# Finding the row maximum of the second attention: one comparison in three as a difference, relu and an add-and-maximum

### What does this kernel compute?

```python
attn = jnp.einsum('bqd,bkd->bqk', q, k)
rel_h = jnp.einsum('bhwc,hkc->bhwk', r_q, Rh)
rel_w = jnp.einsum('bhwc,wkc->bhwk', r_q, Rw)
attn = (attn.reshape(B * nh, H, W, H, W) + rel_h[:, :, :, :, None] + rel_w[:, :, :, None, :]).reshape(B * nh, N, N)
attn = jax.nn.softmax(attn, axis=-1)
out = jnp.einsum('bqk,bkd->bqd', attn, v)
```

### What was edited?

Keys 1536 to 1919 (the fifth of six pieces of a row) are replaced, in the copy of the keys that the maxima use, by their difference from keys 1920 to 2303, the sixth piece. The constant rows of that copy are changed on the host's side; GpSimd subtracts the 32 channel rows once in each stage. In one step of three (a "round") the fifth piece's matmul thus gives s5 - s6. ScalarE writes relu(s5 - s6) to SBUF, and one VectorE instruction adds it to s6 and takes the maximum along the row. The bank of the difference is free when ScalarE has read it. In a round the difference's matmul stands between the step's two blocks of scores, in the other steps behind both. VectorE takes three of a unit's nine low halves (steps 1, 4 and 7) in place of two, the ring of exponentials has four slots in place of three, and the values are multiplied three steps behind the scores in place of two.

```diff
-    RING = 3
-    LAG = 2
+    RING = 4
+    LAG = 3
-    OF_DVE = (3, 7)
+    OF_DVE = (1, 4, 7)
...
+    rival_m = strip_m.copy()
+    rival_m[:, RIVALS] -= strip_m[:, RIVALS.stop:RIVALS.stop + PIECE]
...
+                elif before % 2 == 0 and is_round(before // 2):
+                    if due(rounds(g - (j < 2), before // 2)):
+                        pe.wait_ge(lead_ready, rounds(g - (j < 2), before // 2))
                 elif due(g * UNIT_PIECES + j - 1):
                     pe.wait_ge(bank_read, g * UNIT_PIECES + j - 1)
...
+                    scores_of(n, b, k, 0)
+                    if later and is_round(later[1]):
+                        max_piece(later[0], side, later[1], 0)
+                    scores_of(n, b, k, 1)
+                    if later and not is_round(later[1]):
                         max_piece(later[0], side, later[1], 0)
...
+                nc.scalar.activation(lead[:, done % 2, :], max_acc[:, piece_bank(g, u, j), 0:PIECE],
+                                     ACT.Relu).then_inc(lead_ready, 1)
...
+                if is_round(m):
+                    done = rounds(g, m)
+                    dve.wait_ge(lead_ready, done)
+                    dve.wait_ge(bank_filled, g * UNIT_PIECES + first + 2)
+                    nc.vector.tensor_tensor_reduce(
+                        out=winner[:, done % 2, :], in0=max_acc[:, piece_bank(g, u, first + 1), 0:PIECE],
+                        in1=lead[:, done % 2, :], scale=1.0, scalar=LOWEST, op0=ALU.add, op1=ALU.max,
+                        accum_out=part_max[:, u % 2, first // PIECES, PARTS - 1:PARTS]).then_inc(bank_read, 2)
...
+                pool.wait_ge(max_in[b], (h + 1) * MAX)
+                ours = k_m[0:D, b, RIVALS]
+                nc.gpsimd.tensor_tensor(ours, ours, k_m[0:D, b, RIVALS.stop:RIVALS.stop + PIECE],
+                                        ALU.subtract).then_inc(rivals_ready, 1)
```

More of the change, by code:

```diff
@@ L36 @@
 PIECES = TOK // PIECE
+RIVALS = slice(TOK - 2 * PIECE, TOK - PIECE)
+LOWEST = -3.0e38
 QT = UNIT // 128
@@ L123, in shape_constants @@
         "one_a0": one_a * big, "one_a1": one_a, "one_b0": one_b * big + ones_row,
-        "one_b1": one_b + ones_row, "one_m0": one_m * big, "one_m1": strip_m,
+        "one_b1": one_b + ones_row, "one_m0": one_m * big, "one_m1": rival_m,
         "mask_a": mask_a, "mask_b": mask_b, "mask_m": mask_m, "share": share, "spread": spread,
@@ L1406, in attention_full @@
     UNIT_PIECES = STEP_PIECES * PAIRS
+    ROUNDS = PIECES // 2
+    PARTS = PIECES - 1
     AHEAD = PAIRS + 3
     ROW_STEP = 7
+    RIVALS_STEP = 4 * PAIRS - 5
     UNITS = STAGES * NA
@@ L1420, in attention_full @@
     prob_low = ctx.enter_context(nc.sbuf_tensor("fprob_low", [128, RING, SLOT], F16))
-    part_max = ctx.enter_context(nc.sbuf_tensor("fpart_max", [128, 2, QT, PIECES], F32))
+    part_max = ctx.enter_context(nc.sbuf_tensor("fpart_max", [128, 2, QT, PARTS], F32))
+    lead = ctx.enter_context(nc.sbuf_tensor("flead", [128, 2, PIECE], F32))
+    winner = ctx.enter_context(nc.sbuf_tensor("fwinner", [128, 2, PIECE], BF16))
     neg_max = ctx.enter_context(nc.sbuf_tensor("fneg_max", [128, QT, 128], F16))
@@ L1445, in attention_full @@
     bank_read = sem("fbank_read")
+    rivals_ready = sem("frivals_ready")
+    lead_ready = sem("flead_ready")
     neg_clear = sem("fneg_clear")
@@ L1475, in piece_bank, with is_round, rounds @@
         return (u + j + (1 if j < 2 else 0)) % 2
+    def is_round(m):
+        return m % ROUNDS == ROUNDS - 1
+    def rounds(g, m):
+        return g * QT + m % PAIRS // ROUNDS + 1
     def row_of(n, k):
@@ L1577, in max_piece @@
                 behind_row = not (isinstance(g, int) and g == 0)
+                before = j - 2 if j >= 2 else j + UNIT_PIECES - 2
                 if behind_row and j == 3:
@@ L1600, in row_of_max, with scores_of @@
                 last.then_inc(row_ready, 1)
-            def scores_of(n, b, p):
+            def scores_of(n, b, p, j):
                 a, k = p // PAIRS, p % PAIRS
[L1605 to L1616, removed]
+                if j == 0:
+                    if k == 0:
+                        pe.wait_ge(row_copied, n * NA + a + 1)
+                    if due(n * STEPS + p - 1):
+                        pe.wait_ge(prob_ready, n * STEPS + p - 1)
+                tile = 2 * k + j
+                bank = scores[:, 2 * (p % 2) + j, 0:UNIT]
+                nc.tensor.matmul(bank, k_a[:, b, tile * 128:(tile + 1) * 128],
+                                 q_a[:, b, tile // NA, a * UNIT:(a + 1) * UNIT], start=True, stop=False)
+                last = nc.tensor.matmul(bank, k_b[:, tile % NA], q_b[:, b, a * UNIT:(a + 1) * UNIT],
+                                        start=False, stop=True)
+                if j == 1:
+                    last.then_inc(score_ready, 1)
             def weighted(n, b, p):
@@ L1630, in weighted @@
                     nc.tensor.matmul(out_acc[:, a % 2, 0:QT * VW], ident[:, :], zeros[:, :], start=True, stop=False)
-                high = prob[:, p % RING, :].bitcast(BF16)[:, 1::2]
-                low = prob_low[:, p % RING, :]
+                high = prob[:, (n * STEPS + p) % RING, :].bitcast(BF16)[:, 1::2]
+                low = prob_low[:, (n * STEPS + p) % RING, :]
                 for j in range(2):
@@ L1644, in _ @@
             pe.wait_ge(max_in[0], MAX)
+            pe.wait_ge(rivals_ready, 1)
             for m in range(AHEAD):
@@ L1657, in stage @@
                         row_of_max(*coming)
-                    scores_of(n, b, k)
                     if k + AHEAD == STEPS and not is_last(n):
                         pe.wait_ge(max_in[1 - b], (h + 1 + b) * MAX)
+                        pe.wait_ge(rivals_ready, n + 2)
                     later = ahead(n, k)
                     side = b if k + AHEAD < STEPS else 1 - b
-                    if later:
+                    scores_of(n, b, k, 0)
[3 more added lines that the diff above has]
+                    if later and not is_round(later[1]):
                         max_piece(later[0], side, later[1], 0)
@@ L1706, in _, with leads @@
             nc.scalar.activation(warm[:, :], ident[0:1, 0:1], ACT.Exp)
-            place_row(0, 0, 0)
+            def leads(n, m):
+                u = m // PAIRS
+                g = n * NA + u
+                j = 2 * (m % PAIRS)
+                done = rounds(g, m)
+                act.wait_ge(bank_filled, g * UNIT_PIECES + j + 1)
+                if due(done - 2):
+                    act.wait_ge(bank_read, (done - 3) // QT * UNIT_PIECES + ((done - 3) % QT + 1) * PIECES)
+                nc.scalar.activation(lead[:, done % 2, :], max_acc[:, piece_bank(g, u, j), 0:PIECE],
+                                     ACT.Relu).then_inc(lead_ready, 1)
+            for m in range(AHEAD):
+                if m - AHEAD + PAIRS == ROW_STEP:
+                    place_row(0, 0, 0)
+                if is_round(m):
+                    leads(0, m)
             def exps(n, k):
@@ L1713, in exps @@
                     act.wait_ge(prob_used, free)
-                nc.scalar.activation(prob[:, k % RING, :].rearrange("p (j n) -> p j n", j=2),
+                nc.scalar.activation(prob[:, (n * STEPS + k) % RING, :].rearrange("p (j n) -> p j n", j=2),
                                      scores[:, 2 * (k % 2):2 * (k % 2) + 2, 0:UNIT], ACT.Exp).then_inc(prob_ready, 1)
@@ L1722, in stage @@
                         place_row(*coming, b if coming[1] else 1 - b)
+                    later = ahead(n, k)
+                    if later and is_round(later[1]):
+                        leads(*later)
                     exps(n, k)
@@ L1745, in low_part @@
             engine.wait_ge(prob_ready, n * STEPS + k + 1)
-            engine.tensor_tensor(prob_low[:, k % RING, :], prob[:, k % RING, :],
-                                 prob[:, k % RING, :].bitcast(BF16)[:, 1::2], ALU.subtract).then_inc(done, 1)
+            slot = (n * STEPS + k) % RING
+            engine.tensor_tensor(prob_low[:, slot, :], prob[:, slot, :],
+                                 prob[:, slot, :].bitcast(BF16)[:, 1::2], ALU.subtract).then_inc(done, 1)
         @block.vector
@@ L1754, in maxima @@
                 g = n * NA + u
[L1755 to L1758, removed]
+                first = m % PAIRS * STEP_PIECES
+                if is_round(m):
+                    done = rounds(g, m)
+                    dve.wait_ge(lead_ready, done)
[4 more added lines that the diff above has]
+                        accum_out=part_max[:, u % 2, first // PIECES, PARTS - 1:PARTS]).then_inc(bank_read, 2)
+                else:
+                    for j in range(first, first + STEP_PIECES):
+                        dve.wait_ge(bank_filled, g * UNIT_PIECES + j + 1)
+                        nc.vector.reduce_max(part_max[:, u % 2, j // PIECES, j % PIECES:j % PIECES + 1],
+                                             max_acc[:, piece_bank(g, u, j), 0:PIECE],
```

(12 more changed lines are left out.)

### What does the profiler show before the change?

One profiled execution on the slowest core, in us unless ns is written; L12 is line 12 of the kernel. 1 busy time (PEld: TensorE's weight loads), 2 busy tenths in 40 slices (PEclk: granted clock), 3 DMA queues, 4 the chain that ended last, 5 costly groups with the idle time before them and its releaser, 6 DMA issues. The chain is left out here.

```text
span 3220.3 us, 82906 instructions
## 1 busy us (share of the span) xinstructions
PE 2905.4 (90%) x34200; PEld 1874.4 (58%) x34200; DVE 2476.7 (77%) x5171; ACT 1861.9 (58%) x3434; POOL 1902.8 (59%) x1561
## 2 busy tenths in 40 slices
PE   4996999997579885999999999999999999999977
PEld 2453677774335442666666666666666666666644
DVE  6754888885666534888888888888888888888854
ACT  3333676664344432666666666666666666666655
POOL 3452555552110123777777777777777777777762
PEclk9896999998789986999999999999999999999989
DMA  3326555555437658322222222222222233332115
GB/s 142 155 89 147 135 135 141 142 140 192 143 108 215 195 131 203 63 51 52 51 52 52 51 51 51 51 52 52 51 51 51 52 61 59 58 59 54 21 42 147
DMA packets 219836, 301.91 MB, mean 94 GB/s; under 512 B 134394, under 2 KB 172884, under 8 KB 213972
## 3 DMA queue, kind: packets, MB, share of 16 engines
q1 hardware_dynamic: 219460, 296.62, 37.7%
HBM read 196.56 MB, written 92.64 MB: 90 GB/s over the span
## 5 line engine op out<-in xcount | busy, mean ns | idle before, releaser
L1746 POOL TENSOR_TENSOR fprob_low<-fprob 128x768 f16<-128x768 f32 x1008 | 1449.2, 1468 | 445.2 <-ACT fprob L1714 445.2
L1757 DVE TENSOR_REDUCE fpart_max<-fmax_acc 128x1 f32<-128x384 f32 x2592 | 1354.0, 556 | 252.0 <-PE fmax_acc L1585 235.9
L1714 ACT ACTIVATE fprob<-fscores 128x768 f32<-128x768 f32 x1296 | 1049.3, 810 | 592.5 <-PE fscores L1614 592.4
L1585 PE MATMUL fmax_acc<-fk_m,fq_m 128*128 128x384 f16 x2592 | 847.8, 327 | 32.6 <-DMA fident<-in_ident 27.6
L1612 PE MATMUL fscores<-fq_a,fk_a 128*128 128x384 f16 x2592 | 843.0, 325 | 10.6 <-DMA fk_m<-in_one_m 10.6
L1614 PE MATMUL fscores<-fq_b,fk_b 97*128 97x384 f16 x2592 | 846.9, 327 | 0.0
L1638 PE MATMUL fout_acc<-fv,fprob 128*128 128x65 f16 x7776 | 609.4, 191 | 2.5 <-POOL fprob_low L1746 2.1
L1639 PE MATMUL fout_acc<-fv,fprob_low 128*128 128x33 f16 x7776 | 593.8, 179 | 0.0
L1638 PEld LDWEIGHTS fout_acc<-fv,fprob 128*128 128x128 bf16 x7776 | 541.6, 97 | 76.5 <-POOL fprob_low L1746 5.2
L1639 PEld LDWEIGHTS fout_acc<-fv,fprob_low 128*128 128x128 f16 x7776 | 485.6, 96 | 72.5
L1131 POOL TENSOR_TENSOR prob_low<-prob 128x242 f16<-128x242 f32 (+2 forms) x360 | 250.0, 717 | 254.7 <-ACT prob L1089 252.9
(11 more groups left out here) (134 smaller groups left out, 3980.5 us busy)
## 6 DMA issues: line engine op xcount, KB each, us to landing
q_a<-q_hi SPq DMA_DIRECT2D x48, 432.0 KB, 5.7
fq_a<-q_hi SPq DMA_DIRECT2D x48, 432.0 KB, 7.6
q_a<-q_lo SPq DMA_DIRECT2D x24, 432.0 KB, 7.5
row_bias<-bias_slot SPq DMA_DIRECT2D x24, 432.0 KB, 6.8
col_bias<-bias_slot SPq DMA_DIRECT2D x72, 144.0 KB, 4.7
fq_a<-q_lo SPq DMA_DIRECT2D x24, 432.0 KB, 8.6
fq_a<-col_bias SPq DMA_DIRECT2D x24, 432.0 KB, 16.8
fq_b<-row_bias SPq DMA_DIRECT2D x24, 432.0 KB, 5.8
```

Of the source, the lines that this page charges most:

```text
L1585: nc.tensor.matmul(max_acc[:, piece_bank(g, u, j), 0:PIECE], q_m[:, b, tile * 128:(tile + 1) * 128], k_m[:, b, piece * PIECE:(piece + 1) * ...
L1714: nc.scalar.activation(prob[:, k % RING, :].rearrange("p (j n) -> p j n", j=2), scores[:, 2 * (k % 2):2 * (k % 2) + 2, 0:UNIT], ACT.Exp).t ...
L1746: engine.tensor_tensor(prob_low[:, k % RING, :], prob[:, k % RING, :], prob[:, k % RING, :].bitcast(BF16)[:, 1::2], ALU.subtract).then_inc ...
L1757: nc.vector.reduce_max(part_max[:, u % 2, j // PIECES, j % PIECES:j % PIECES + 1], max_acc[:, piece_bank(g, u, j), 0:PIECE], axis=AX.X).th ...
```

### What were the times without the change?

| | us |
|---|---|
| time, median of 3 runs | 3226.82 (3225.55 to 3229.48) |
| profiled execution, its own time | 3222.15 |
| its span | 3220.3 |
| TensorE busy, matmuls | 2905.4 (90%) |
| VectorE busy | 2476.7 (77%) |
| ScalarE busy | 1861.9 (58%) |
| GpSimd busy | 1902.8 (59%) |

### What did the forecast say?

It took TensorE to set the second attention's pace, 12.88 us a unit with some loss to VectorE's late banks; ending two waits, 0.38 us x 144 units = 55 us, gave 3172 us, 3148 to 3200 at 8 in 10.

### Did it help?

Faster: a run takes 1.5% less time than it did.

The changed kernel takes 3176.35 us (3171.55 to 3181.22, 4 runs) against 3226.78 us before: a ratio of 0.9846 with a 95% interval of 0.9835 to 0.9858, or 50.4 us less. The prediction was 3172 us, 3148 to 3200. The profiled execution has a span of 3172.2 us.

What follows compares the result with a forecast made beforehand.

Steps and rivals of the forecast that it cites:

- the place of VectorE's work: Second attention: low half and add-and-maximum take about 1.6 us in a round for 2.0; next two steps 1.04 against 1.32.
- The sum forecast for VectorE: Second attention's loop: VectorE's work for a unit falls by only 0.0 to 0.4 us.
- its own terms: VectorE, per unit: six reductions of 0.52 us go; three add-and-maximums of 0.6 to 0.75 and a 0.95 us low half come.
- two waits of 0.18 to 0.2 us: Second attention, weight loads behind VectorE's low halves: both waits a unit should end, 0.38 us x 144 units = 55 us.
- the add-and-maximum at 0.6 to 0.75 us: VectorE in a round: about 0.58 us scaled from the low half's 1.23 ns a column, 0.6 to 0.75 with writing the maximum.
- The way to a slower kernel that it priced: Add-and-maximum at half rate, 1.3 us: VectorE's unit 13.7 us, 0.8 above 12.88, kernel near 3340 us; slower given 0.08.
- The wait at the row of the maximum: Second attention, the step with the row of the maximum: this wait was expected to stay; no separate size given.
- The longer lag: Values three steps behind the scores: covers the delay from the relu's ScalarE work beside the exponentials; no size given.
- The third low half: VectorE, second attention: one more low half a unit, counted as 0.95 us added.

### Why was the prediction right?

The main cause of the 50 us is that VectorE's low half (its subtraction that makes the low half of an exponential) no longer delays the bank of the next piece of the maximum. Before, a low half of 0.95 us in front of two reductions of 0.52 us made the weight load of that piece wait 0.40 us and the step take 1.50 us in place of 1.32, twice in a unit of nine steps. Now every low half of VectorE shares its step with one add-and-maximum of 0.64 us, such waits are of 0.2 us, and a step with one takes 1.32 us. A unit went from 12.89 to 12.52 us, and the two steps of 1.50 us are all that changed in it. The same kernel with the longer lag and the third low half but with plain reductions took 3273.26 us; with the difference, relu and add-and-maximum 3176.35 us. Half of these 97 us are such waits, the other half a step with the row of the maximum that is late without the difference (2.22 us in place of 1.89).

- The prediction put the gain down to the place of VectorE's work, not to its sum: right, and shown, though not by the two kernels alone. From one to the other VectorE's busy time fell by 49.3 us (2476.7 to 2427.4), as much as the kernel's time. But with the same three low halves moved one step earlier, in front of plain reductions, the kernel took 3366.03 us, 190 us more, with VectorE busy 2397.1 us. And with the difference alone, the low halves and the lag left as before the change, VectorE was busy only 2269.1 us and the kernel took 3282.42 us, 57 us more than before the change. The sum forecast for VectorE, 0.0 to 0.4 us less a unit, held too: 0.34 (its own terms, with 0.75 us for the add-and-maximum, reach down to -0.1).
- It let two waits of 0.18 to 0.2 us a unit end, worth 55 us: right. Two steps a unit lost 0.18 us each, and 50.4 us in all were measured.
- It put the add-and-maximum at 0.6 to 0.75 us: right, it holds VectorE 0.64 us. The way to a slower kernel that it priced, 1.3 us for this operation, is not what ran.
- The wait at the row of the maximum was to stay: right. The row's matmuls wait 32.1 us in 130 waits before and 32.2 in 131 after, and the step with the row takes 1.89 us in both.
- The longer lag was to cover the delay of the exponentials: right, but the prediction gave it no price. With the lag put back to two steps the kernel took 3209.58 us, 33.2 us more. About 23 us of that are waits for GpSimd's low halves in every unit, and about 14 us come once in a stage, where GpSimd subtracts the keys just when VectorE makes a low half, which then takes 1.71 us in place of 0.95 (the two come to slightly more than what was measured). The lag pays only together with the difference: added alone to the kernel before, it made it slower, 3258.77 us, because it moves VectorE's adding of the two output halves in front of a low half.
- The third low half was counted only as 0.95 us more on VectorE. With two of them, both in steps with an add-and-maximum, the changed kernel took 3203.69 us. So the third is worth 27 us, and not because TensorE waits for GpSimd without it: five low halves in a row on GpSimd then reach into VectorE's low half of step 4, which takes 1.27 us, and the row of the maximum is late.

The difference without the other two parts took 3282.42 us. Neither the difference nor the lag brings a gain alone (the third low half was not tried by itself). The two together, with VectorE's two low halves moved to steps with an add-and-maximum, bring 22 us (3203.69 us against 3225.57), and the third low half the rest. The prediction took the three as one design and priced only the waits at the banks. That its number came so close rests on two parts that it did not price: without the lag or without the third low half the time would have lain above its range of 3148 to 3200 us.

### What carries over to other kernels?

Before taking work off an engine, find out in which step its lateness is felt, and put its long operation where least else must be done by that engine before the next deadline: here the same operations one step away were worth 190 us. The length of a wait is not its price: here weight loads that waited 0.22 us left the step at 1.32 us, and a wait of 0.40 us made it 1.50. Take the price from the distance between the starts of two steps. Equal shares of busy time before and after do not mean equal work, since the faster kernel does the same work in less time: here VectorE's share stayed at 88% and its work fell by 49.3 us. And a change of several parts is judged as a whole: the longer lag cost 31 us without the difference and saved 33 us with it.

### What did the runs show of the hardware?

VectorE's subtraction of two SBUF operands and GpSimd's subtraction hold each other up. GpSimd's difference of the keys, 32 x 384 in f16, took 897 ns at 1230.19 us, with VectorE not subtracting, and 1617 to 1626 ns in all of the 21 times between 1400 and 3080 us in the changed kernel. One of these starts just behind a low half of VectorE:

```profile
2508.70 0.95 DVE L1796 TENSOR_TENSOR fprob_low<-fprob 128x768 f16<-128x768 f32 x1
2508.79 1.63 POOL L1875 TENSOR_TENSOR fk_m<-fk_m 32x384 f16<-32x384 f16 x1
```

The other way round, VectorE's low half grew from 0.95 to 1.27 us where GpSimd was still busy for the first 0.46 us of it (the kernel with two low halves on VectorE), and to 1.71 us where GpSimd's subtraction of the keys had started 0.01 us before it (the kernel with the lag of two), which itself took 0.90 us. In each case the one that starts second is the longer one, by 0.73, 0.32 and 0.76 us for 0.86, 0.46 and 0.89 us side by side. The Trainium skill, SBUF — State Buffer, section Who interferes with whom, says that a VectorE instruction with two SBUF inputs contends with a GpSimd instruction that reads SBUF; these rows agree.

The add-and-maximum's result costs a second instruction of 83 ns. The Trainium skill, VectorE: DVE Perf Modes, section Two Vector instructions with no wait between them, says that an op that also writes its accumulator is two instructions; the trace agrees, with 395 of each between 1400 and 3080 us.
